# Layer norm, dense graph product and projection on one core: the transposed h of the self term made from the transposed x

**Profiler page.** The page is one execution under the profiler, slowest core; times in us unless marked ns, Lnnn a source line. Parts: engine busy times, 40 slices in busy tenths (PEclk is TensorE's granted clock), DMA queues, the critical chain, the costliest instruction groups (busy, mean ns, idle before and its releaser), DMA issues.

```text
span 747.2 us, 8435 instructions
## 1 busy us (share of the span) xinstructions
PE 737.3 (99%) x3260; PEld 606.8 (81%) x3260; DVE 652.9 (87%) x517; ACT 564.5 (76%) x448; POOL 9.0 (1%) x21
## 2 busy tenths in 40 slices
PE   7999999999999999999999999999999999999998
PEld 5678888888888888888888888888888888888886
DVE  5899999999999999988988888888888888888875
ACT  5877788878777888877877677777777777777773
POOL 0000000000000000000000000000000000000000
PEclk9999999999999999999999999999999999999999
DMA  8999999999999999999999999999999999999990
GB/s 330 403 378 407 393 383 418 375 420 378 411 407 380 423 365 410 379 393 385 403 380 393 371 370 394 394 363 375 386 376 386 380 369 381 373 394 358 379 379 37
DMA packets 42855, 281.69 MB, mean 377 GB/s; under 512 B 4992, under 2 KB 5504, under 8 KB 10176
## 3 DMA queue, kind: packets, MB, share of 16 engines
q1 hardware_dynamic: 41184, 277.10, 94.9%
q0 software_dynamic: 1200, 3.93, 1.3%
q10 hardware_dynamic: 432, 0.13, 0.1%
HBM read 276.96 MB, written 4.19 MB: 376 GB/s over the span
## 4 chain that ended last, share of the span: by engine, by line
PE 94%; DVE 2%; DMA 1%; ACT 1%; SPq 1%; issue 0%; DVEq 0%; ACTq 0%
PE bank L429 30%; PE bank L420 30%; PE bank L423 30%; DVE a_lo L307 2%; DMA raw<-adj_in 1%; PE bank L440 1%; ACT a_hi L215 1%; PE bank L463 0%; PE bank L447 0%; PE bank L461 0%; PE bank L445 0%; PE bank L462 0%; PE bank L446 0%; SPq L157 0%; SPq L173 0%; ACT h L223 0%
## 5 line engine op out<-in xcount | busy, mean ns | idle before, releaser
L307 DVE TENSOR_TENSOR a_lo<-raw,a_hi 128x2048 fp32r<-128x2048 f32 x255 | 582.1, 2289 | 77.6 <-PE bank L429 67.2
L215 ACT CAST a_hi<-raw 128x2048 fp32r<-128x2048 f32 x255 | 487.0, 1915 | 163.1 <-PE bank L429 149.0
L420 PE MATMUL bank<-a_hi,h_hi 128*128 128x512 f32 x1020 | 274.8, 391 | 2.8 <-ACT a_hi L215 2.8
L429 PE MATMUL bank<-a_lo,h_hi 128*128 128x512 f32 x1024 | 275.2, 391 | 1.1 <-DVE a_lo L307 0.9
L423 PE MATMUL bank<-a_hi,h_lo 128*128 128x512 f32 x1020 | 273.7, 390 | 0.0
L429 PEld LDWEIGHTS bank<-a_lo,h_hi 128*128 128x128 f32 x1024 | 192.3, 188 | 43.4 <-DVE a_lo L307 3.4
L423 PEld LDWEIGHTS bank<-a_hi,h_lo 128*128 128x128 f32 x1020 | 192.1, 188 | 40.2
L420 PEld LDWEIGHTS bank<-a_hi,h_hi 128*128 128x128 f32 x1020 | 190.1, 188 | 42.1 <-issue 2.4
L223 ACT ACTIVATE h<-base,shift,rstd 128x128 f32<-128x128 f32 x128 | 52.8, 483 | 2.6 <-DVE shift L345 2.6
L318 DVE BATCH_NORM_STATS2 moments<-base 128x6 f32<-128x128 f32 x64 | 17.8, 286 | 2.3 <-DMA base<-x_in 2.3
L198 POOL DMA_DIRECT2D out<-strip_sb x15 | 8.3, 551 | 709.8 <-DVE strip_sb L367 709.8
(11 more groups left out here) (51 smaller groups left out, 90.8 us busy)
## 6 DMA issues: line engine op xcount, KB each, us to landing
raw<-adj_in SPq DMA_DIRECT2D x255, 1024.0 KB, 7.1
strip_sb<-x_t_in SPq DMA_DIRECT2D x16, 256.0 KB, 7.2
out<-strip_sb POOLq DMA_DIRECT2D x15, 256.0 KB, 6.8
base<-x_in SPq DMA_DIRECT2D x7, 512.0 KB, 8.5
raw<-adj_in SPq DMA_DIRECT2D x4, 256.0 KB, 6.4
base<-x_in SPq DMA_DIRECT2D x2, 256.0 KB, 5.0
out<-strip_sb SPq DMA_DIRECT2D x2, 128.0 KB, 1.8
w<-w_t_in ACTq DMA_DIRECT2D x2, 64.0 KB, 3.8
```

The source lines that it names most:

```text
L215: nc.scalar.copy(a_hi[:, c % HI, :], raw[:, c % RAW, :]).then_inc(hi_ready, 1)
L307: nc.vector.tensor_tensor(a_lo[:, c % LO, :], raw[:, c % RAW, :], a_hi[:, c % HI, :].bitcast(F32), ALU.subtract).then_inc(lo_ready, 1)
L420: nc.tensor.matmul(bank[:], h_hi[:, tile, :], a_hi[:, c % HI, n * BANK:(n + 1) * BANK], start=first, stop=False)
L429: mm = nc.tensor.matmul(bank[:], h_hi[:, tile, :], a_lo[:, c % LO, n * BANK:(n + 1) * BANK], start=False, stop=last)
```

**Starting point.**

| what | value |
|---|---|
| time, median of 3 runs | 748.63 us (748.61 to 749.05) |
| time of the profiled execution | 748.97 us, span 747.2 us |
| PE busy | 737.3 us (99%) |
| DVE busy | 652.9 us (87%) |
| ACT busy | 564.5 us (76%) |
| DMA | 281.69 MB, mean 377 GB/s |
| DMA from 200 to 370 us | 395 GB/s at busy share 1.00, PE busy 170.00 us |
| DVE L351 on 128x512, SBUF to SBUF | 652 ns mean of one |
| six products of a group (L445 to L463) | 408.70 to 410.06 us |
| last idle product ends, first h_hi ends | 7.86 us, 8.86 us |
| chain that ended last | PE 94%; DVE 2%; DMA 1%; ACT 1% |

**Reference program.**

```python
def _layernorm(x, axis=-1, eps=1e-05):
    m = jnp.mean(x, axis=axis, keepdims=True)
    v = jnp.var(x, axis=axis, keepdims=True)
    return (x - m) / jnp.sqrt(v + eps)

h = jnp.maximum(_layernorm(x, axis=-1), 0.0)
neigh = adj @ h
x = x + (h @ W_self.T + neigh @ W_neigh.T + b)
```

**Change tried.** The group's h is no longer made again and transposed. Each row's `rstd` and `shift` are stored once to DRAM (at c = 122, and the queue waits for the stores), and for each group a load spreads 512 values of both to all 128 partitions. VectorE multiplies the transposed x by the one and adds the other, ScalarE applies Relu and rounds, VectorE forms the rest. The row order of x and adj in memory changes with it (row p * 64 + t on partition p), with tiles of the same size. `rows` and `scaled` lie in `base`, whose x is no longer needed then. The last 10 idle products of 256 columns on 128 rows become 8 of 512 columns on 64 rows, alternating between the halves of the rows and two banks. The diff, without the declarations of semaphores:

```diff
--- before.py
+++ after.py
@@ -51,6 +51,8 @@
 GATHERED = {i: max(c for c, (a, b) in GATHER.items() if b <= BATCHES[i][1]) for i in range(1, len(BATCHES))}
...
+NORMS_AT = 122
 X_AT = {1: 2} | {max(4, 2 * BATCHES[i][0] - 27): i for i in range(3, len(BATCHES))}
...
-def graph_layer(nc, x, x_t, adj, w_t, bias, out):
+def graph_layer(nc, x, x_t, adj, w_t, bias, norms, out):
     with ExitStack() as ctx:
@@ -83,6 +85,9 @@
         base = sb("base", [P, TILES, D])
...
+        rows = base[:, 0:2 * PER, :].rearrange("p (n t) d -> p n (t d)", n=2)
+        scaled = base[:, 2 * PER:3 * PER, :].rearrange("p t d -> p (t d)")
         h_hi = sb("h_hi", [P, TILES, D], F32R)
@@ -98,7 +103,6 @@
         bias_col = sb("bias_col", [P, 1])
-        identity = sb("identity", [P, P])
         moments = sb("moments", [P, TILES, 6])
@@ -167,6 +171,12 @@
+            def load_rows(q):
...
+                if q:
+                    sp.wait_ge(shifted_ready, q)
+                sp.dma_start(rows, norms[:, q * BANK:(q + 1) * BANK].partition_broadcast(P)).then_inc(rows_loaded, 16)
...
             load_x(0)
@@ -176,8 +186,14 @@
                     load_x(X_AT[c])
+                if c == NORMS_AT:
+                    sp.wait_ge(norm_ready, len(BATCHES))
+                    for n, place in enumerate((rstd, shift)):
+                        sp.dma_start(norms[n, :].rearrange("(p t) -> p t", p=P), place[:]).then_inc(norms_stored, 16)
+                    sp.wait_ge(norms_stored, 2 * 16)
                 for q in range(GROUPS):
                     if c == finish_at(q):
+                        load_rows(q)
                         load_x_t(q)
@@ -189,10 +205,6 @@
         def _(pool):
-            nc.gpsimd.memset(identity[:], 0.0).then_inc(identity_zero, 1)
-            pool.wait_ge(identity_zero, 1)
-            nc.gpsimd.affine_select(out=identity[:], in_=identity[:], compare_op=ALU.not_equal, fill=1.0,
-                                    base=0, pattern=[[-1, P]], channel_multiplier=1).then_inc(identity_ready, 1)
             for q in range(LAST):
@@ -235,26 +247,17 @@
-            def normalise_again(q):
-                if q < STAGES:
-                    act.wait_ge(h_lo_ready, GROUPS + 1)
-                else:
-                    act.wait_ge(turned, q - STAGES + 1)
-                for n in range(PER):
-                    mm = normal(h[:, q % STAGES, n, :], q * PER + n)
-                mm.then_inc(again_ready, 1)
-
             def bring_sum(q):
...
-            def bring_turned(q):
-                act.wait_ge(turned, q + 1)
+            def own_hi(q):
+                act.wait_ge(shifted_ready, q + 1)
                 if q:
                     act.wait_ge(projected, q)
-                nc.scalar.copy(ht_hi[:], work[:]).then_inc(ht_hi_ready, 1)
+                nc.scalar.activation(ht_hi[:], scaled, ACT.Relu).then_inc(ht_hi_ready, 1)
@@ -281,14 +284,12 @@
                 for q in range(GROUPS):
-                    if c == finish_at(q):
-                        normalise_again(q)
                     if c == extract_at(q) and q < LAST:
                         bring_sum(q)
-                    if c == finish_at(q) + 4:
-                        bring_turned(q)
+                    if c == finish_at(q) + 5:
+                        own_hi(q)
             act.wait_ge(chunk_used, CHUNKS)
-            act.wait_ge(turned, LAST)
+            act.wait_ge(h_lo_ready, GROUPS + 1)
             for n in range(2):
@@ -356,9 +357,24 @@
-            def turned_lo(q):
+            def scale(q):
+                dve.wait_ge(rows_loaded, 16 * (q + 1))
+                dve.wait_ge(xt_loaded[q % SLOTS], 16 * (q // SLOTS + 1))
+                if q:
+                    dve.wait_ge(ht_lo_ready, q)
+                nc.vector.tensor_tensor(scaled, strip_sb[:, q % SLOTS, :], rows[:, 0, :],
+                                        ALU.mult).then_inc(scaled_ready, 1)
...
+            def shift_over(q):
+                dve.wait_ge(scaled_ready, q + 1)
+                nc.vector.tensor_tensor(scaled, scaled, rows[:, 1, :], ALU.add).then_inc(shifted_ready, 1)
...
+            def own_lo(q):
                 dve.wait_ge(ht_hi_ready, q + 1)
-                nc.vector.tensor_tensor(ht_lo[:], work[:], ht_hi[:].bitcast(F32), ALU.subtract).then_inc(ht_lo_ready, 1)
+                if q:
+                    dve.wait_ge(projected, q)
+                nc.vector.scalar_tensor_tensor(out=ht_lo[:], in0=scaled, scalar=0.0, in1=ht_hi[:].bitcast(F32),
+                                               op0=ALU.max, op1=ALU.subtract).then_inc(ht_lo_ready, 1)
@@ -403,9 +419,12 @@
                         sum_lo(q)
-                    if c == finish_at(q) + 4:
-                        turned_lo(q)
-            dve.wait_ge(xt_loaded[LAST % SLOTS], 16 * (LAST // SLOTS + 1))
+                    if c == finish_at(q) + 1:
+                        scale(q)
+                    if c == finish_at(q) + 2:
+                        shift_over(q)
+                    if c == finish_at(q) + 5:
+                        own_lo(q)
             for n in range(2):
@@ -430,18 +449,13 @@
-            def turn(q):
-                pe.wait_ge(again_ready, q + 1)
+            def self_term(q):
+                pe.wait_ge(ht_lo_ready, q + 1)
...
                 if q:
...
                     pe.wait_ge(n_lo_ready, WORK + 1)
-                for t in range(PER):
-                    mm = nc.tensor.transpose(work[:, t * P:(t + 1) * P], h[:, q % STAGES, t, :], identity[:])
-                mm.then_inc(turned, 1)
-
-            def self_term(q):
-                pe.wait_ge(ht_lo_ready, q + 1)
                 nc.tensor.matmul(work[:], w_hi[:, 0, :], ht_hi[:], start=True, stop=False)
@@ -449,6 +463,7 @@
                 pe.wait_ge(ht_lo_ready, LAST + 1)
+                pe.wait_ge(out_ready, LAST)
                 for n in range(2):
@@ -467,8 +482,10 @@
                 nc.tensor.matmul(psum[7][:], a_lo[:, 1, 0:P], a_lo[:, 1, 0:BANK], start=True, stop=True)
-            for n in range(10):
-                mm = nc.tensor.matmul(psum[7][:, 0:HALF], a_lo[:, 1, 0:P], a_lo[:, 1, 0:HALF], start=True, stop=True)
+            for n in range(8):
+                rows_half = slice(n % 2 * P // 2, (n % 2 + 1) * P // 2)
+                mm = nc.tensor.matmul(psum[6 + n % 2][:], a_lo[rows_half, 1, 0:P], a_lo[rows_half, 1, 0:BANK],
+                                      start=True, stop=True)
             mm.then_inc(warmed, 1)
@@ -480,7 +497,6 @@
-            pe.wait_ge(identity_ready, 1)
             for c in range(1, CHUNKS):
@@ -504,8 +520,6 @@
                 for q in range(GROUPS):
-                    if c == finish_at(q) + 1:
-                        turn(q)
                     if c == finish_at(q) + 6:
@@ -528,11 +542,11 @@
     for c, (t, e) in enumerate(ORDER):
-        blocks[c] = adj[e * CHUNK:(e + 1) * CHUNK, t * P:(t + 1) * P].T
-    blocks[FIRST:] = (adj[wide:].reshape(GROUPS - WIDE, BANK, STRIP_CHUNKS, PER, P).transpose(0, 2, 4, 3, 1)
+        blocks[c] = adj[e * CHUNK:(e + 1) * CHUNK, t::TILES].T
+    blocks[FIRST:] = (adj[wide:].reshape(GROUPS - WIDE, BANK, P, STRIP_CHUNKS, PER).transpose(0, 3, 2, 4, 1)
                       .reshape(CHUNKS - FIRST, P, CHUNK))
     arrays = {
-        "x": np.ascontiguousarray(x.reshape(TILES, P, D).transpose(1, 0, 2)),
+        "x": np.ascontiguousarray(x.reshape(P, TILES, D)),
         "x_t": np.ascontiguousarray(x.reshape(GROUPS, BANK, D).transpose(0, 2, 1)),
@@ -541,6 +555,7 @@
     out = nc.dram_tensor("out", (GROUPS, P, BANK), F32, kind="ExternalOutput").ap()
-    graph_layer(nc, aps["x"], aps["x_t"], aps["adj"], aps["w_t"], aps["bias"], out)
+    norms = nc.dram_tensor("norms", (2, N), F32).ap()
+    graph_layer(nc, aps["x"], aps["x_t"], aps["adj"], aps["w_t"], aps["bias"], norms, out)
     r = run_bass_kernel_spmd(nc, [{name + "_in": a for name, a in arrays.items()}], core_ids=[0])
```

More of the change, by code:

```diff
@@ L122, in graph_layer @@
         warmed = sem("warmed")
-        identity_zero = sem("identity_zero")
-        identity_ready = sem("identity_ready")
+        norms_stored = sem("norms_stored")
+        rows_loaded = sem("rows_loaded")
         moments_ready = sem("moments_ready")
@@ L138, in graph_layer @@
         chunk_used = sem("chunk_used")
-        again_ready = sem("again_ready")
-        turned = sem("turned")
+        scaled_ready = sem("scaled_ready")
+        shifted_ready = sem("shifted_ready")
         ht_hi_ready = sem("ht_hi_ready")
```

**After the run.** Slower: a run takes 0.82% more time than it did.

The changed kernel takes 755.21 us (753.13 to 756.46, 5 runs) where the kernel before takes 748.61 us in the same session: a ratio of 1.0082, 95% interval [1.0068, 1.0097]. It is 6.6 us slower. The profiled execution spans 753.9 us.

What follows compares the result with a forecast made beforehand. TensorE, never idle in the second half, was taken as the bound, with the row loads' DMA traffic as the risk. 748.6 - 7.4 (transposes) + 1 (wait for the stores) = 742.2 us, range 739.5 to 755.

Steps and rivals of the forecast that it cites:

- Dropping the transposes: Second half, TensorE's path: four transposes cost 0.46 us a group; 16 groups give back 7.4 us.
- VectorE's two added operations a group: Second half, VectorE: 0.7 us each, issued at different chunks, against 1.75 us of slack; said to hold.
- The added row loads: Second half, DMA queues: 9.4 MB a group in about 23.1 us, 408 GB/s, said to fit but barely.
- The strongest way to the other side: Second half, DMA: small packets allow only 395 GB/s, 23.9 us a group, about 754 us; slower by over 0.2% given 0.26.
- The queue's once-only wait for the stores of the statistics: Loading queue: holds back loads about one landing, 7.1 us; five buffers hide most, 1 us charged once.
- The new idle products: Start-up, TensorE: longer by half a microsecond at most; old ones end a microsecond ahead of h_hi, so cost nothing.

Runs made afterwards that it cites:

- The runs that lay 1 MB apart: The changed kernel with row loads taken from adj, each partition reading its own addresses in two runs 1 MB apart: 741.76 us, ratio 0.991.
- the 4 KB layout: The changed kernel with the statistics laid out in DRAM so each partition's row-load share is one 4 KB run, not two of 2 KB: 741.74 us.

**Why the prediction was wrong.**

The main cause of the outcome: in the change all 128 partitions read the same two runs of 2 KB, and these lie exactly 32 KB apart in DRAM. With nothing edited but that distance, 34 KB instead of 32, the kernel took 742.69 us instead of 755.21, and a group 23.12 us instead of 23.93 (the kernel before: 23.60). What makes two shared runs at that distance slow is not shown.

- **Dropping the transposes gives back 0.46 us a group on TensorE's path.** Right. Wherever the row loads did no harm (left out, or read from other addresses) a group took 23.11 or 23.12 us, 0.48 us less than before.
- **VectorE's two added operations a group fit into its slack.** Right. Each took 685 ns against 0.7 us estimated. With 15 of the 16 row loads left out and all of these operations in place, the kernel took 744.0 us; with the multiply and the add left out and the row loads in place, 754.3 us.
- **The added row loads fit beside the chunks: 9.4 MB in 23.1 us, 408 GB/s, fit "but barely".** The rate as such did fit: 414 GB/s from 380 to 560 us with TensorE busy in all 180.00 us, and 408 GB/s from 560 to 700 us, once the shared runs were 34 KB apart. The step that failed is the one under it, which priced a row load by its bytes alone and its addresses at nothing. At the change's addresses the queues moved 397 GB/s over the same stretch at a busy share of 1.00, a row load landed after 10.3 us instead of 8.1, and chunk loads behind it came too late to be hidden by five buffers. The term missing in the sum is 23.93 - 23.12 = 0.81 us a group, measured over 14 groups; taken for the 15 row loads after the first it is 12.2 us, of the 13.0 us between the forecast of 742.2 and the measured 755.2 us. With the runs 34 KB apart the kernel took 742.7 us, so the other terms of the sum stand.
- **The strongest way to the other side: with the added small packets the DMA engines sustain only 395 GB/s.** It had the size (23.9 us a group, 754 us) and the place (row loads that hold up the chunks), and slower was given a chance of one in four. Its reason, that small packets lower the sustained rate, fell: 2 KB packets from addresses of each partition's own took 742.1 us, and shared adjacent runs of 2 KB, in exactly the packet counts of the change, 742.7 us. That its 395 GB/s came so near the measured 397 is luck: 395 GB/s was what the kernel before moved from 200 to 370 us with TensorE fully busy, and no limit, as the 414 GB/s show.
- **The queue's once-only wait for the stores of the statistics, 1 us.** Undersized in the change: with the stores issued early from ScalarE's queue the first group came 2.6 us sooner and the kernel took 752.9 us, 2.3 us less. It is not the larger part, and each group still took 24.01 us. It is no fixed price either: with the wait in place and harmless row loads the first group came 0.2 to 2.2 us later than without the wait, and these kernels took 741.7 to 742.7 us, about the forecast with its 1 us.
- **The new idle products, at most half a microsecond longer, cost nothing.** The length was missed: they ended at 7.42 + 1.21 = 8.63 us where the old ones had ended at 7.86, and the difference lies in the 14 idle products ahead of them, which nobody changed (6.03 us against 5.21); the new ones took 1.21 us against 1.35. TensorE still waited 0.79 us after them for the first part of h, and nothing speaks against the outcome, though the margin is small: where the rows were loaded only once, h was ready earlier and its first product followed the last idle one without a gap, at 8.64 us. In the changed kernel TensorE began the same products of the start-up (the last group of four ahead of 22 us) at 21.95 us where it had been 21.88, and the small difference comes with a first load of x that VectorE waited 2.91 us for instead of 2.35.

The Trainium skill, page "DMA: Bandwidth & Descriptors", section "Latency and other measured facts", has a row on HBM row pitch at large powers of two: tiles whose rows are 512 KiB to 8 MiB apart are copied at 207 down to 103 GB/s, and padding a pitch of 4 MiB by 4 KiB restores the full rate; it calls the aliasing of HBM channels an inference. That row is about the distance from one partition's bytes to the next one's, and the case here is another: two runs of one load, both read by all partitions. The traces agree with the remedy in it, at a distance of 32 KB, where 2 KB of padding gave all of it back. The runs that lay 1 MB apart showed no loss, but their partitions lay 8 KB apart, so they don't test that row. Whether channels or banks are what the two runs share, no run here shows.

The Trainium skill, page "DMA: Bandwidth & Descriptors", section "Specifications", puts the fabric ceiling at 435 GB/s. From 12 to 30 us the kernels here move 424 or 425 GB/s, from 370 to 380 us up to 427, and 414 GB/s were held for 180 us; the traces agree, as none of these is above it. (Over 3 us a reading of 437 GB/s occurs, at a busy share of 1.04, more than the whole; so short a stretch reads too high.)

What stays open: whether other distances than 32 KB (16 KB, 64 KB, 33 KB) cost as much with shared reads, and whether rows of each partition's own at exactly 32 KB would; neither was run. So it is shown that the 32 KB between the shared runs is what costs, but not that it needs the sharing.

**What to carry to other kernels.**

When a kernel spreads a small table from DRAM to all partitions beside a stream that keeps the DMA busy share near 1.00, its price need not be its bytes over the rate: look at which addresses all partitions read at once, keep the runs of one load adjacent or pad a power-of-two distance between them (shown here for 32 KB alone), and time that alone. Read the price as the gap that the load opens in the stream behind it, against the slack of the load buffers.

**What the runs showed of the hardware.**

- A load of 512 KB in 256 packets of 2 KB, the same two runs for all partitions: 10.3 us to landing with the runs 32 KB apart, 8.1 us at 34 KB, 8.5 us when adjacent, beside chunk loads of 1 MB. With the runs 32 KB apart the chunk load behind it took 11.7 us in the group looked at, with 34 KB 8.6 us. The busy share of the DMA engines was 1.00 in the slow case and 1.01 in the fast, so the share does not tell them apart; the GB/s do (397 and 414 from 380 to 560 us).
- VectorE read the rows with a stride of 128 elements in runs of 64 (the 4 KB layout) in 685 ns, the time that it took for unbroken rows.
- The granted clock from 12 to 30 us was 0.91 in the kernel before and 1.00 in the changed one, but 0.91 again in the kernel that loads the rows once, whose first 30 us have the same instructions. So the idle products alone did not decide it. In both kernels where it fell it was 0.58 or 0.59 from 15 to 18 us, for most of that time at the lower of its two levels (1.2 against 2.4 GHz), and TensorE had been busy 0.97 and 0.47 us of the 3 us before (in the second the fall began within them, at 0.84); in the changed kernel, where it did not fall, 1.37 us. No time here hangs on it: the kernel that loads the rows once was at the same products of the start-up (21.63 us) 0.3 us earlier than the changed one (21.95 us).
